# A three-layer graph convolution after a graph block and its norm: weights applied after the neighbour sum, one scaled array kept, four nodes to a partition

## The chip, the cores and the metric

The kernel runs on one core of one Trainium2 chip. The metric is the time of one execution in microseconds of device time. The kernel before took 4035.95 us, the median of three runs (4030.79 to 4044.33).

## The reference

There are 50000 nodes with 256 features, and 50000 edges with 128 features each, sorted by their destination. Two blocks follow each other; only the second is altered in its mathematics.

```
# block 1 (GIN): msg = relu(x[src] + edge_attr @ W_edge + b_edge); agg = segment_sum(msg, dst)
h  = relu(((1 + eps) * x + agg) @ W1 + b1) @ W2 + b2
h  = relu(batch_norm(h) * gamma + beta)
x1 = layernorm(x + h)
# block 2 (GCN): self loops added, deg = number of edges into a node, dinv = deg ** -0.5
norm = dinv[src] * dinv[dst]
def layer(h, W, b):
    h = h @ W.T
    agg = segment_sum(h[src] * norm, dst)
    return relu(agg + b)
h   = layer(layer(layer(x1, W1, b1), W2, b2), W3, b3)
out = layernorm(x1 + h)
```

Everything is float32. Dense products are made from operands that are split into a rounded part and the rest (`_hi`, `_lo`, type fp32r), as three products: hi with hi, lo with hi, hi with lo.

## The kernel before

The nodes are cut into 196 pairs of 256 rows or 98 quads of 512 rows. `gin_pass` and `norm_pass` go by pairs, `gcn_pass` (run twice) and `last_pass` by quads. Each pass is one block in which every engine runs its own program: `pipeline` or `quad_pipeline` calls a `step` for each pair or quad, and `at(k)` in it is the pair or quad that is k steps behind. So the order of the work on an engine is the order of the lines in its `step`, and semaphores tie the engines together.

- SP issues the plain loads and stores. `quad_rows` (L410) says which node lies where: row p of tile j is node j*128 + p of the quad, so that each partition holds four rows from four places of the array.
- POOL gathers. `gather_quads` (L424) issues, for each quad, five indirect DMAs (L435) that fetch the source rows of up to 640 edges, 128 a time, one row of 1 KB to a partition. It waits until the slot of four quads before has been read.
- VectorE makes selection matrices (`select_columns`, L446): a row for each gathered edge, with a one in the column of its destination. The sum over neighbours is then a product on TensorE.
- `norm_pass` (L1070) applies the batch norm, transposes back (L1214), adds x, takes the layer norm, stores x1 (L1131), and multiplies x1 with the first GCN weight (L483, L501), scales it by dinv (L1181) and stores it as `ga` (L1134). Beside that, POOL and TensorE count degrees (L1148, L1203).
- `gcn_pass` (L1316) loads the quad's own rows, adds bias times the root of the degree to them (L1412), transposes them into the sum (L1380), adds the neighbours' rows by selection (L1388, 20 products of up to 384 columns for a quad), takes relu (L1433, L1403), multiplies with the next layer's weight (L1370, 24 products of 256 columns), scales (L1446) and stores.
- `last_pass` (L1453) adds the third layer's neighbours in plain float32 (L1510, L1518), scales and adds the bias (L1534), adds relu of it to x1 (L1548), and takes the layer norm (L1564, L1571, L1591, L1541, L1553, L1585).

In a matrix product the first operand of the call is the one that is loaded into the array ahead of the product (a weight load, PEld in the profile), and the second one streams. In the search for each quad's first edge, before the passes, such a load reads its 98 columns at a step of four floats, since `TILES` is 4:

```
nc.tensor.matmul(found[0:NQ, t, 0:COLS + 3],
                 chosen[:, t:t + NT].rearrange("p (q t) -> p q t", t=TILES)[:, :, 0],
                 rows[:], start=True, stop=True).then_inc(looked, 1)
```

All other loads of the kernel before read neighbouring floats.

Of the kernel before, what the change touches and what calls it, by code (L numbers as in the profile page):

```python
# [20 lines left out]
P = 128  # L21
D = 256
# [3 lines left out]
PAIR = 2 * P  # L26
# [27 lines left out]
QUAD_PEEL = 2  # L54
QUAD_MAX_LAG = 6
# [96 lines left out]
def constants(nc, keep, dram):  # L152

    c = keep
    with ExitStack() as stack:
# [7 lines left out]
        row_i = m.sb("row_number_i", [2, 1], I32)  # L163
        base_i = m.sb("base_i", [P, TABLE_QUADS, BLOCKS], I32)
        row = m.sb("row_number", [2, 1])
        with nc.Block() as block:

            @block.sync
            def _(sp):
# [4 lines left out]
                for name in ("w1", "w2", "g1", "g2", "g3"):  # L174
                    load(c[name][:], dram[name].rearrange("(c p) m -> p c m", p=P))
# [6 lines left out]
            def _(act):  # L182

                for name in ("b_edge", "gb1", "gb2", "gb3"):
                    act.dma_start(c[name][:], dram[name].rearrange("(o d) -> o d", o=1)
                                  .broadcast_to([P, D])).then_inc(c["rows_in"], 16)
# [23 lines left out]
            def _(dve):  # L210
# [5 lines left out]
                nc.vector.memset(c["b_edge2"][:].bitcast(F32), 0.0).then_inc(dve_done, 1)  # L216
                nc.vector.memset(c["starts"][:], 0.0)
# [7 lines left out]
                for name in SPLIT:  # L225
                    nc.vector.tensor_copy(c[name + "_hi"][:], c[name][:]).then_inc(dve_done, 1)
                dve.wait_ge(dve_done, len(SPLIT) + 2)
                for name in SPLIT:
                    nc.vector.tensor_tensor(c[name + "_lo"][:], c[name][:], c[name + "_hi"][:].bitcast(F32),
# [7 lines left out]
                nc.vector.tensor_scalar(row_hi[:], c["b_edge2"][0:2, :].bitcast(F32), row[:, 0:1], None, ALU.mult)\  # L237
                    .then_inc(dve_done, 1)
                dve.wait_ge(dve_done, len(SPLIT) + 5)
                nc.vector.tensor_tensor(c["b_edge2"][0:2, :], pair_b[:], row_hi[:], ALU.subtract)  # L240


def search(nc, keep, dram):
# [4 lines left out]
    with ExitStack() as stack:  # L248
# [23 lines left out]
        dst_in = m.sem("dst_in")  # L272
# [4 lines left out]
        with nc.Block() as block:  # L277

            @block.sync
            def _(sp):  # L280
                sp.dma_start(dst_i[:, 0:COLS], dram["dst"][0:P * COLS].rearrange("(p c) -> p c", p=P))\
                    .then_inc(dst_in, 16)
                sp.dma_start(dst_i[:, COLS:COLS + 2],
                             dram["dst"][COLS:COLS + P * COLS].rearrange("(p c) -> p c", p=P)[:, 0:2])\
                    .then_inc(dst_in, 16)
# [13 lines left out]
            def _(dve):  # L299
# [7 lines left out]
                dve.wait_ge(dst_in, 32)  # L307
# [54 lines left out]
class Quad:  # L362


    def __init__(self, group, place):
        self.group, self.place = group, place
        self.q = group * QUAD_RING + place
        self.slot, self.turn, self.b = place, group, place % 2

# [52 lines left out]

# [20 lines left out]
def select_columns(nc, c, quad, select):  # L443

    for b, (first, end) in enumerate(SPAN):
        last = nc.vector.tensor_scalar(select[:, b, 0:(end - first) * P], c["iota32"][:, first * P:end * P],  # L446
                                       c["place"][:, bass.ds(quad.q, 1), b], None, ALU.is_equal)
    return last
# [47 lines left out]
def dense_rows(nc, out, parts, weight):  # L496

    terms = [(h, a, w) for h in range(2) for a, w in products(parts, weight)]
    for j in range(2):
        for n, (h, a, w) in enumerate(terms):  # L500
            last = nc.tensor.matmul(out[:, j], a[:, h, j * P:(j + 1) * P], w[:, h],  # L501
                                    start=n == 0, stop=n == len(terms) - 1)
    return last


# [17 lines left out]


def layer_stats(nc, rows, stats, stats_steps):

    for j in range(2):
        last = nc.vector.bn_stats(stats[:, j], rows[:, j])
    last.then_inc(stats_steps, 1)


def layer_variance(nc, dve, pair, stats, mv, stats_steps, spare):

    dve.wait_ge(stats_steps, pair.q * 2 + 1)
    nc.vector.memset(spare, 0.0)
    for j in range(2):
        last = nc.vector.bn_aggr(mv[:, j], stats[:, j])
    last.then_inc(stats_steps, 1)


def general_sum(nc, keep, dram, number, source, gin):
# [12 lines left out]
    with ExitStack() as stack:  # L554
# [22 lines left out]
        if gin:  # L577
            hi_i = m.sb("gen_hi_i", [P, 1], I32)
            lo_i = m.sb("gen_lo_i", [P, 1], I32)
            hi = m.sb("gen_hi", [P, 1])  # L580
# [11 lines left out]
        with nc.Block() as block:  # L592
# [60 lines left out]
            def _(dve):  # L653
                fast = dve.value_load(c["fast_i"][0:1, 0:1], min_val=0, max_val=1)
                with dve.If(fast == 0):
# [4 lines left out]
                    with dve.Fori(0, NT) as e:  # L660
# [8 lines left out]
                        if gin:  # L669
                            nc.vector.tensor_scalar(hi_i[:], ids[:, 1:2], 7, None, ALU.arith_shift_right)\  # L670
                                .then_inc(hist_steps, 1)
                            nc.vector.tensor_scalar(lo_i[:], ids[:, 1:2], P - 1, None, ALU.bitwise_and)\
                                .then_inc(hist_steps, 1)
                            dve.wait_ge(hist_steps, e * 7 + 2)
# [1003 lines left out]
```

## Time and profile before

| what | us |
|---|---|
| median of three runs | 4035.95 |
| the profiled execution's own time | 4045.6 |
| its span, first to last instruction | 4043.8 |
| search and constants | 0 to 54 |
| gin_pass | 54 to 1286 |
| batch norm and norm_pass | 1286 to 1910 |
| gcn_pass, first | 1910 to 2640 |
| gcn_pass, second | 2648 to 3370 |
| last_pass | 3377 to 4043 |

The passes follow one another with a barrier between them, so the span is their sum, and each is to be read by itself: the engine that is full differs from pass to pass. Over the whole span TensorE is busy for 91%, VectorE for 86%, GpSimd for 60%, ScalarE for 54%. A busy TensorE is not TensorE at its peak, since its products overlap; for it the distance from start to start is the price.

### The profile page before, as it was taken

The numbers are of one execution on the slowest core, as the hardware profiler recorded it, in microseconds if no ns is written. First come the engines' busy times: TensorE is split into PE (matmuls) and PEld (weight loads), VectorE is DVE, ScalarE is ACT, GpSimd is POOL, SyncE is SP. The second block draws the span as 40 slices with busy tenths as digits, with TensorE's granted clock in tenths as the row PEclk, the third lists the DMA queues.
The fourth block names the chain that finished last, engine by engine and source line by source line (L and its number), as shares of the span: only waits on it lengthen the run. The fifth ranks groups of instructions, "written<-read, shape, count | busy, mean of one in ns | idle before, by whom it ended". The sixth has DMA issues, their size and how long they took to land. (4 is left out here: it accounts for less than half of the span.)

```text
span 4043.8 us, 97888 instructions
## 1 busy us (share of the span) xinstructions
PE 3694.1 (91%) x27650; PEld 3536.5 (87%) x27650; DVE 3468.3 (86%) x9627; ACT 2181.6 (54%) x4634; POOL 2434.4 (60%) x2466
## 2 busy tenths in 40 slices
PE   4999999999996888887899999979999998999998
PEld 4999999999996777777899999979999997888887
DVE  6888888888886999998788888858888886999998
ACT  1565665656664888887455555535555552333333
POOL 4444444444431555453777777767777775777775
PEclk8999999999998999999999999989999998999999
DMA  5555555555551999999677777657776777999998
GB/s 128 160 156 153 151 153 155 159 156 153 154 154 66 328 349 347 347 348 317 189 220 214 221 217 214 203 172 222 218 220 215 218 224 227 322 325 319 319 320 265
DMA packets 861216, 909.25 MB, mean 225 GB/s; under 512 B 144090, under 2 KB 760884, under 8 KB 861108
## 3 DMA queue, kind: packets, MB, share of 16 engines
q1 hardware_dynamic: 763680, 702.33, 53.9%
q0 software_dynamic: 94080, 205.13, 17.9%
q10 hardware_dynamic: 3348, 0.55, 0.1%
q8 instruction: 43, 0.70, 0.1%
q14 instruction: 65, 0.53, 0.0%
HBM read 651.36 MB, written 308.28 MB: 237 GB/s over the span
## 5 line engine op out<-in xcount | busy, mean ns | idle before, releaser
L435 POOL DMA_INDIRECT rows<-ga_scratch,node_i x980 | 1056.5, 1078 | 364.0 <-issue 295.6
L435 POOL DMA_INDIRECT rows<-x_in,node_i x490 | 516.9, 1055 | 664.1 <-DVE raw L990 515.4
L435 POOL DMA_INDIRECT rows<-gb_scratch,node_i x490 | 555.2, 1133 | 174.3 <-issue 148.4
L1388 PE MATMUL gcn_agg_ps<-gcn_select,gcn_rows_hi 128*128 128x256 f32 (+2 forms) x1960 | 558.6, 308 | 13.4 <-DVE gcn_rows_lo L1419 13.4
L1370 PE MATMUL gcn_g_ps<-g_hi,gcn_ht_hi 128*128 128x256 f32 x1568 | 464.6, 296 | 99.2 <-ACT gcn_g L1446 98.8
L1388 PE MATMUL gcn_agg_ps<-gcn_select,gcn_rows_lo 128*128 128x256 f32 (+2 forms) x1960 | 538.5, 303 | 0.0
L1148 POOL TENSOR_SCALAR hot_node<-iota,node_in_tile 128x128 bf16<-128x128 f16 x490 | 301.8, 635 | 368.1 <-PE deg_ps L1203 267.2
L1439 ACT CAST gcn_rows_hi<-rows 128x1280 fp32r<-128x1280 f32 x196 | 248.3, 1267 | 506.3 <-DMA rows<-gb_scratch,node_i 250.3
L1518 PE MATMUL fin_agg_ps<-rows,fin_select 128*128 128x256 f32 x2156 | 485.0, 381 | 6.5 <-DMA rows<-ga_scratch,node_i 6.4
L1518 PEld LDWEIGHTS fin_agg_ps<-rows,fin_select 128*128 128x128 f32 x2156 | 410.6, 191 | 66.6 <-issue 7.3
L1370 PE MATMUL gcn_g_ps<-g_lo,gcn_ht_hi 128*128 128x256 f32 x1568 | 451.4, 288 | 0.0
L1370 PE MATMUL gcn_g_ps<-g_hi,gcn_ht_lo 128*128 128x256 f32 x1568 | 451.1, 288 | 0.0
L1419 DVE TENSOR_TENSOR gcn_rows_lo<-rows,gcn_rows_hi 128x256 fp32r<-128x256 f32 x980 | 345.7, 417 | 87.8 <-ACT gcn_rows_hi L1439 87.1
L902 ACT ACTIVATE h1t_hi<-h1t_ps,b_sb 128x256 fp32r<-128x256 f32 x392 | 164.9, 472 | 470.5 <-issue 355.9
L1370 PEld LDWEIGHTS gcn_g_ps<-g_hi,gcn_ht_hi 128*128 128x128 f32 x1568 | 306.0, 195 | 109.8 <-issue 78.4
L1403 DVE SCALAR_TENSOR_TENSOR gcn_ht_lo<-gcn_agg_ps,gcn_ht_hi 128x1024 fp32r<-128x1024 f32 x196 | 240.0, 1224 | 180.6 <-ACT gcn_ht_hi L1433 179.7
L1388 PEld LDWEIGHTS gcn_agg_ps<-gcn_select,gcn_rows_hi 128*128 128x128 f32 x1960 | 371.8, 190 | 14.3 <-DVE gcn_rows_lo L1419 14.2
L1388 PEld LDWEIGHTS gcn_agg_ps<-gcn_select,gcn_rows_lo 128*128 128x128 f32 x1960 | 372.1, 190 | 0.0
L1412 DVE SCALAR_TENSOR_TENSOR gcn_own_b<-gb_sb,root_degree,gcn_own 128x256 f32<-128x256 f32 x784 | 327.1, 478 | 26.3 <-DMA gcn_own<-gb_scratch 14.5
L1433 ACT ACTIVATE gcn_ht_hi<-gcn_agg_ps 128x1024 fp32r<-128x1024 f32 x196 | 202.4, 1033 | 228.1 <-PE gcn_agg_ps L1388 227.5
L1446 ACT ACTIVATE gcn_g<-gcn_g_ps,one_by_degree 128x256 f32<-128x256 f32 x784 | 306.5, 474 | 3.4 <-PE gcn_g_ps L1370 3.4
L1370 PEld LDWEIGHTS gcn_g_ps<-g_hi,gcn_ht_lo 128*128 128x128 f32 x1568 | 306.1, 195 | 0.0
(175 smaller groups left out, 11425.4 us busy)
## 6 DMA issues: line engine op xcount, KB each, us to landing
own<-x_in SPq DMA_DIRECT2D x196, 256.0 KB
h_scratch<-h2t SPq DMA_DIRECT2D x196, 256.0 KB, 2.2
h2t_in<-h_scratch SPq DMA_DIRECT2D x196, 256.0 KB, 3.9
x_sb<-x_in SPq DMA_DIRECT2D x196, 256.0 KB, 4.6
x_scratch<-x SPq DMA_DIRECT2D x196, 256.0 KB, 4.4
ga_scratch<-g_out SPq DMA_DIRECT2D x196, 256.0 KB, 4.5
gcn_own<-ga_scratch SPq DMA_DIRECT2D x98, 512.0 KB, 5.5
gb_scratch<-gcn_g SPq DMA_DIRECT2D x98, 512.0 KB, 3.5
```

The costliest lines, as they stand in the source:

```text
L435: pool.indirect_dma_start(out=c["rows"][:, slot, b], out_offset=None, in_=source[:, :], in_offset=bass.IndirectOffsetOnAxis(ap=c["node"][: ...
L902: last = nc.scalar.activation(out[:, b, h], h1t_ps[:, h], ACT.Relu, bias=c["b1"][:, h:h + 1])
L1148: last = nc.gpsimd.tensor_scalar(hot_node[:, quad % 2, b], c["iota16"][:, 0:P], node_in_tile[:, quad, b:b + 1], None, ALU.is_equal)
L1370: last = nc.tensor.matmul(g_ps[:, b, j], a[:, h, j * P:(j + 1) * P], w[:, h], start=n == 0, stop=n == len(terms) - 1)
L1388: last = nc.tensor.matmul(agg_ps[:, b, h, first * P:end * P], rows[:, b, k, h * P:(h + 1) * P], select[:, b, k, 0:(end - first) * P], star ...
L1403: nc.vector.scalar_tensor_tensor(out=ht_lo[:, b], in0=agg_ps[:, b], scalar=0.0, in1=ht_hi[:, b].bitcast(F32), op0=ALU.max, op1=ALU.subtrac ...
L1412: last = nc.vector.scalar_tensor_tensor(out=own_b[:, b, j], in0=bias[:], scalar=c["root"][:, quad.tile(j)], in1=own[:, s, j], op0=ALU.mult ...
L1419: last = nc.vector.tensor_tensor(rows_lo[:, b, k], c["rows"][:, s, k], rows_hi[:, b, k].bitcast(F32), ALU.subtract)
L1433: nc.scalar.activation(ht_hi[:, b], agg_ps[:, b], ACT.Relu).then_inc(h_rounded, 1)
L1439: nc.scalar.copy(rows_hi[:, b], c["rows"][:, s]).then_inc(rows_rounded, 1)
L1446: last = nc.scalar.activation(g[:, s, j], g_ps[:, quad.b, j], ACT.Identity, scale=c["dinv2"][:, quad.tile(j)])
L1518: last = nc.tensor.matmul(agg_ps[:, b, j], select[:, b, k, column:column + P], c["rows"][:, s, k], start=False, stop=k == blocks[-1], skip ...
```

## The change

The layer's weight now comes after the sum over neighbours, which the algebra allows: the sum of (h W) over neighbours is (the sum of h) W. So `norm_pass` makes no dense product any more and stores one array only, x1 times dinv; the first `gcn_pass` gathers from that. The dense product of each layer stands behind its own sum, so `last_pass` gets one too, and becomes like `gcn_pass`. The bias is no longer added on VectorE but by a fourth kind of product, the root of the degree (three rows, `root_row`) times the bias (`bias_row`). `last_pass` takes x1 times dinv back by the degree, works on rows scaled by the root of the degree, and lets its layer norm undo the scale: VectorE sums while it adds, ScalarE squares and sums. All quads have four neighbouring nodes to a partition: `quad_rows` is now `(p j) d -> p j d`, a run of 4 KB, and what had been a tile of 128 neighbouring columns is now every fourth column (`tile_columns`). `norm_pass` goes by quads, and `batch_norm_scale` is merged into it. `gin_pass` keeps its work and stores h2 in the quads' order.

```
 def quad_rows(dram, q):
-    return dram[bass.ds(q * QUAD, QUAD), :].rearrange("(j p) d -> p j d", p=P)
+    return dram[bass.ds(q * QUAD, QUAD), :].rearrange("(p j) d -> p j d", j=4)
+def tile_columns(cols, j):
+    return cols.rearrange("p (n j) -> p j n", j=4)[:, j]
+def load_root_rows(sp, c, dram, quad, landed):
+    sp.dma_start(c["root_row"][0:3, quad.slot].bitcast(F32), dram["root_rows"][:, bass.ds(quad.q * QUAD, QUAD)])\
+        .then_inc(landed, 16)
+def sum_columns(nc, c, pe, quad, out, own, rows_hi, rows_lo, select, rows_split, select_done):
+    for h in range(2):
+        for j in range(4):
+            nc.tensor.matmul(tile_columns(out[:, h], j), own[:, s, j, h * P:(h + 1) * P], c["ident"][:],
+                             start=j == 0, stop=False, is_transpose=True, skip_group_check=True)
+    pe.wait_ge(rows_split, quad.done())
+    pe.wait_ge(select_done, quad.done())
...
+def dense_nodes(nc, c, quad, out, parts, weight, layer):
+    for j in range(4):
+        nc.tensor.matmul(out[:, j], c["root_row"][:, quad.slot, j * P:(j + 1) * P], c["bias_row"][:, layer],
+                         start=True, stop=False)
+        terms = [(h, a, w) for h in range(2) for a, w in products(parts, weight)]
+        for n, (h, a, w) in enumerate(terms):
+            last = nc.tensor.matmul(out[:, j], tile_columns(a[:, h], j), w[:, h],
+                                    start=False, stop=n == len(terms) - 1)
...
 # norm_pass, TensorE
-                        for j in range(2):
+                        for j in range(4):
                             for h in range(2):
                                 last = nc.tensor.transpose(z_ps[:, b, j, h * P:(h + 1) * P],
-                                                           zt[:, b, h, j * P:(j + 1) * P], c["ident"][:])
+                                                           tile_columns(zt[:, b, h], j), c["ident"][:])
-                        transpose_rows(nc, c, x1t_ps[:, b], x1[:, pair.slot]).then_inc(x1_turned, 1)
-                        dense_rows(nc, g_ps[:, b], [x1t_hi[:, b], x1t_lo[:, b]], [c["g1_hi"], c["g1_lo"]])\
-                            .then_inc(dense_done, 1)
 # norm_pass, ScalarE
+                            last = nc.scalar.activation(x1[:, s, j], res[:, s, j], ACT.Identity,
+                                                        bias=shift[:, b, j:j + 1], scale=factor[:, b, j:j + 1])
 # last_pass, VectorE
+                            last = nc.vector.scalar_tensor_tensor(
+                                out=res[:, s, j], in0=x1[:, s, j], scalar=c["deg"][:, quad.tile(j)],
+                                in1=h_ps[:, b, j], op0=ALU.mult, op1=ALU.add, accum_out=total[:, b, j:j + 1])
 # last_pass, ScalarE
+                        nc.scalar.activation(h_ps[:, b], h_ps[:, b], ACT.Relu).then_inc(h_ready, 1)
+                        nc.scalar.copy(agg_hi[:, b], agg_ps[:, b]).then_inc(agg_rounded, 1)
+                            last = nc.scalar.activation(spread[:, b, j], res[:, quad.slot, j], ACT.Square,
+                                                        bias=less_mean[:, b, j:j + 1], accum_out=squares[:, b, j:j + 1])
+                        nc.scalar.copy(rows_hi[:, b], c["rows"][:, s]).then_inc(rows_rounded, 1)
```

Three places show how the order moves. First TensorE in `gcn_pass`, at the end of a quad's sum and the begin of a dense product, before:

```order
L1388 MATMUL gcn_agg_ps<-gcn_select,gcn_rows_hi 128x128
L1388 MATMUL gcn_agg_ps<-gcn_select,gcn_rows_lo 128x128
L1370 MATMUL gcn_g_ps<-g_hi,gcn_ht_hi 128x256
L1370 MATMUL gcn_g_ps<-g_hi,gcn_ht_lo 128x256
L1370 MATMUL gcn_g_ps<-g_lo,gcn_ht_hi 128x256
```

and now:

```order
L499 MATMUL gcn_agg_ps<-gcn_select,gcn_rows_hi 128x128
L499 MATMUL gcn_agg_ps<-gcn_select,gcn_rows_lo 128x128
L508 MATMUL gcn_h_ps<-bias_row,root_row 128x256
L512 MATMUL gcn_h_ps<-g_hi,gcn_agg_hi 128x256
L512 MATMUL gcn_h_ps<-g_hi,gcn_agg_lo 128x256
L512 MATMUL gcn_h_ps<-g_lo,gcn_agg_hi 128x256
```

The order is the same; each of a quad's four tiles has one product more, for the bias, and the loads of L512 (of `gcn_agg_hi` and `gcn_agg_lo`) read every fourth float.

Second, VectorE in `gcn_pass`, one quad, before (`own_b` is the sum of own rows and bias, `ht_lo` the rest after rounding the summed rows):

```order
L1403 SCALAR_TENSOR_TENSOR gcn_ht_lo<-gcn_agg_ps,gcn_ht_hi 128x1024
L1412 SCALAR_TENSOR_TENSOR gcn_own_b<-gb_sb,root_degree,gcn_own 128x256 x4
L446 TENSOR_SCALAR gcn_select<-iota,place 128x256
L446 TENSOR_SCALAR gcn_select<-iota,place 128x384 x2
L1419 TENSOR_TENSOR gcn_rows_lo<-rows,gcn_rows_hi 128x256 x5
```

and now:

```order
L1418 TENSOR_TENSOR gcn_agg_lo<-gcn_agg_ps,gcn_agg_hi 128x1024
L482 TENSOR_SCALAR gcn_select<-iota,place 128x256
L482 TENSOR_SCALAR gcn_select<-iota,place 128x384 x2
L482 TENSOR_SCALAR gcn_select<-iota,place 128x128
L1427 TENSOR_TENSOR gcn_rows_lo<-rows,gcn_rows_hi 128x256 x5
```

The four additions of own rows and bias are gone, and nothing stands in their place. Third, ScalarE in `last_pass`, before:

```order
L1591 ACTIVATE fin_sd<-fin_mv,ln_eps 128x4
L1585 ACTIVATE fin_y<-fin_res,fin_shift,fin_rs 128x256 x4
```

and now:

```order
L1610 ACTIVATE fin_h_ps<-fin_h_ps 128x1024
L1616 CAST fin_agg_hi<-fin_agg_ps 128x1024
L1624 ACTIVATE fin_spread,fin_squares<-fin_res,fin_less_mean 128x256 x4
L1632 CAST fin_rows_hi<-rows 128x1280
L1638 ACTIVATE fin_sd<-fin_power 128x4
L1645 ACTIVATE fin_y<-fin_res,fin_shift,fin_rs 128x256 x4
```

The engine had two kinds of work for a quad and now has six, each behind a wait of its own.

## Rows read from the trace of the kernel before

**Rows 1.** Busy time by stretch, one line for a pass; columns named in the first line.
```profile
core 0: us, PE busy (x) PEld busy (x) DVE busy (x) ACT busy (x) POOL busy (x), PEclk, DMA share, GB/s
...
1304.00:1910.00 606.00, 519.31 (x4410) 467.80 (x4410) 581.59 (x2136) 492.92 (x1201) 300.02 (x490) 0.98 1.00 338
1910.00:2640.00 730.00, 661.86 (x5086) 655.81 (x5087) 583.78 (x1470) 361.49 (x584) 561.93 (x490) 0.97 0.68 210
2648.00:3370.00 722.00, 662.60 (x5094) 657.19 (x5095) 583.48 (x1470) 361.70 (x584) 555.19 (x490) 0.97 0.68 212
3377.00:4043.00 666.00, 641.73 (x2940) 560.57 (x2940) 603.02 (x2058) 224.13 (x490) 494.61 (x490) 0.98 0.97 309
```

**Rows 2.** The same view, 100 us in the middle of norm_pass.
```profile
1500.00:1600.00 100.00, 87.54 (x752) 78.77 (x751) 98.28 (x361) 82.99 (x203) 50.94 (x84) 1.00 1.03 347
```

**Rows 3.** Waits in the first gcn_pass: in total, times, longest (us).
```profile
POOL rows L435 <- issue: 147.8, 485, 0.3
...
POOL rows L435 <- DVE gcn_rows_lo L1419: 1.2, 4, 0.3
```

**Rows 4.** Timeline, POOL, one gather of last_pass: start us, us, instruction, idle before.
```profile
3600.99 1.00 POOL L435 DMA_INDIRECT rows<-ga_scratch,node_i  x1 [0.30 <-issue]
```

**Rows 5.** Timeline, weight loads of the first gcn_pass, where each kind of work begins.
```profile
2202.14 0.19 PEld L1370 LDWEIGHTS gcn_g_ps<-g_hi,gcn_ht_hi 128*128 128x128 f32 x1 [2.70 <-ACT gcn_g L1446]
...
2205.02 0.90 PEld L1380 LDWEIGHTS gcn_agg_ps<-ident,gcn_own_b 128*128 128x128 f32 x8
...
2205.89 0.19 PEld L1388 LDWEIGHTS gcn_agg_ps<-gcn_select,gcn_rows_hi 128*128 128x128 f32 x1
...
2208.70 0.19 PEld L1370 LDWEIGHTS gcn_g_ps<-g_hi,gcn_ht_hi 128*128 128x128 f32 x1
```

**Rows 6.** Instructions by line, weight loads: ns min/median/max, first and last start.
```profile
L352 PEld LDWEIGHTS found<-dst_rows,chosen_row x10: 255/286/289, 23.9 to 29.3; 128*98 128x98 f32 x10
...
L359 PEld LDWEIGHTS broken_sum<-nbroken,ones x2: 288/310/333, 35.9 to 36.1; 128*128 128x128 f32 x2
...
L356 PEld LDWEIGHTS start_row<-ident,before x2: 79/80/82, 35.2 to 35.2; 98*1 98x1 f32 x2
...
L1388 PEld LDWEIGHTS gcn_agg_ps<-gcn_select,gcn_rows_hi x1960: 187/188/331, 1926.7 to 3364.3; 128*128 128x128 f32 x196
```

**Rows 7.** Timeline of PE, the search's products and last_pass's; busy time by stretch.
```profile
23.93 6.32 PE L352 MATMUL found<-dst_rows,chosen_row 128*98 128x395 f32 x10 [23.93 <-DVE chosen_row L312]
...
3606.10 4.91 PE L1518 MATMUL fin_agg_ps<-rows,fin_select 128*128 128x256 f32 x22
...
35.10:36.50 1.40, 1.07 (x4) 0.59 (x4) 0.79 (x6) 0.00 (x0) 0.00 (x0) 0.50 0.00 0
```

**Rows 8.** Timeline, ScalarE, in the first gcn_pass and in last_pass.
```profile
2201.97 1.04 ACT L1433 ACTIVATE gcn_ht_hi<-gcn_agg_ps 128x1024 fp32r<-128x1024 f32 x1
2203.36 1.27 ACT L1439 CAST gcn_rows_hi<-rows 128x1280 fp32r<-128x1280 f32 x1 [0.35 <-DMA rows<-ga_scratch,node_i]
2204.53 1.55 ACT L1446 ACTIVATE gcn_g<-gcn_g_ps,one_by_degree 128x256 f32<-128x256 f32 x4
...
3604.59 2.06 ACT L1585 ACTIVATE fin_y<-fin_res,fin_shift,fin_rs 128x256 f32<-128x256 f32 x4
```

**Rows 9.** Timeline, VectorE, in the first gcn_pass and in last_pass.
```profile
2203.04 1.22 DVE L1403 SCALAR_TENSOR_TENSOR gcn_ht_lo<-gcn_agg_ps,gcn_ht_hi 128x1024 fp32r<-128x1024 f32 x1 [0.58 <-ACT gcn_ht_hi L1433]
...
2205.76 1.57 DVE L446 TENSOR_SCALAR gcn_select<-iota,place 128x256 fp32r<-128x256 f32 x5
2207.14 1.76 DVE L1419 TENSOR_TENSOR gcn_rows_lo<-rows,gcn_rows_hi 128x256 fp32r<-128x256 f32 x5
...
3604.69 1.67 DVE L1534 SCALAR_TENSOR_TENSOR fin_agg_ps<-fin_agg_ps,dinv,gb_sb 128x256 f32<-128x256 f32 x4 [0.34 <-PE fin_agg_ps L1518]
```

**Rows 10.** Timeline, VectorE, in norm_pass: the two operations that go, for one pair.
```profile
1500.52 0.72 DVE L1297 TENSOR_SCALAR x<-res,ln_mv,ln_rs 128x256 f32<-128x256 f32 x2
1501.16 0.68 DVE L1305 TENSOR_TENSOR x1t_lo<-x1t_ps,x1t_hi 128x512 fp32r<-128x512 f32 x1
```

More of the change, by code:

```diff
@@ L447, in select_columns @@
                                        c["place"][:, bass.ds(quad.q, 1), b], None, ALU.is_equal)
+    return last
+def sum_columns(nc, c, pe, quad, out, own, rows_hi, rows_lo, select, rows_split, select_done):
+    b, s = quad.b, quad.slot
+    for h in range(2):
[4 more added lines that the diff above has]
+    pe.wait_ge(select_done, quad.done())
+    for k, (first, end) in enumerate(SPAN):
+        for h in range(2):
+            for rows in (rows_hi, rows_lo):
+                last = nc.tensor.matmul(out[:, h, first * P:end * P], rows[:, b, k, h * P:(h + 1) * P],
+                                        select[:, b, k, 0:(end - first) * P], start=False,
+                                        stop=k == BLOCKS - 1 and rows is rows_lo, skip_group_check=True)
+    return last
+def dense_nodes(nc, c, quad, out, parts, weight, layer):
[6 more added lines that the diff above has]
+                                    start=False, stop=n == len(terms) - 1)
     return last
@@ L1164, in step @@
-                    if pair := at(2):
-                        b, s = pair.slot % 2, pair.slot
-                        act.wait_ge(loaded[s], pair.landed(2))
-                        if pair.has(2):
-                            act.wait_ge(z_turned, pair.before(2))
+                    if (quad := at(5)) and quad.place == 0:
+                        act.wait_ge(deg_steps, quad.group * DEG_STEPS + 1)
+                        nc.scalar.activation(root[:], c["deg"][:, bass.ds(quad.group * GROUP_TILES, GROUP_TILES)],
+                                             ACT.Sqrt).then_inc(rooted, 1)
@@ L1313, in _ @@
-                pipeline(dve, step)
-def gcn_pass(nc, keep, dram, name, source, target, bias, weight):
+                    if (quad := at(5)) and quad.place == 0:
+                        degree(quad)
+                    if quad := at(5):
+                        b = quad.b
+                        dve.wait_ge(sd_ready, quad.done())
+                        nc.vector.reciprocal(rs[:, b], sd[:, b]).then_inc(rs_ready, 1)
+                    if quad := at(3):
+                        b, s = quad.b, quad.slot
+                        dve.wait_ge(z_turned, quad.done())
+                        dve.wait_ge(loaded[s], quad.landed(2))
+                        if quad.has(QUAD_RING):
+                            dve.wait_ge(x1_ready, quad.before(QUAD_RING))
+                        nc.vector.tensor_tensor(res[:, s], z_ps[:, b], own[:, s], ALU.add).then_inc(res_added, 1)
@@ new lines, in step @@
+                    if quad := at(5):
+                        b = quad.b
+                        dve.wait_ge(rs_ready, quad.done())
+                        dve.wait_ge(deg_steps, (quad.group + 1) * DEG_STEPS)
+                        if quad.has(2):
+                            dve.wait_ge(x1_ready, quad.before(2))
+                        nc.vector.tensor_tensor(factor[:, b], rs[:, b], c["dinv"][:, bass.ds(quad.q * 4, 4)], ALU.mult)\
+                            .then_inc(scale_ready, 1)
+                    if quad := at(3):
+                        b = quad.b
+                        dve.wait_ge(res_added, quad.done())
+                        for j in range(4):
+                            last = nc.vector.bn_stats(stats[:, b, j], res[:, quad.slot, j])
+                        last.then_inc(stats_done, 1)
@@ L1318, in gcn_pass @@
+                quad_pipeline(dve, step)
+                dve.wait_ge(rows_rounded, 1)
+                nc.vector.tensor_tensor(row_lo[0:parts], row_ps[0:parts], row_hi[0:parts].bitcast(F32), ALU.subtract)\
+                    .then_inc(rows_split, 1)
+def gcn_pass(nc, keep, dram, name, source, target, layer, weight):
     c = keep
@@ L1363, in step @@
                         b = quad.b
[L1364 removed]
+                        pe.wait_ge(agg_split, quad.done())
                         if quad.has(2):
[L1366 to L1371 removed]
@@ L1574, in _ @@
+                    if quad := at(1):
+                        b, s = quad.b, quad.slot
+                        dve.wait_ge(rows_rounded, quad.done())
+                        for k in range(BLOCKS):
+                            last = nc.vector.tensor_tensor(rows_lo[:, b, k], c["rows"][:, s, k],
+                                                           rows_hi[:, b, k].bitcast(F32), ALU.subtract)
+                        last.then_inc(rows_split, 1)
                 quad_pipeline(dve, step)
```

678 lines of the change are left out of this document (331 added, 347 removed).

## The prediction

> **What bounds the kernel now.** I read the busy time by stretch first, since the passes do not overlap. In norm_pass the DMA engines are full (share 1.00, 338 GB/s) and VectorE is busy for 582 of 606 us [rows 1]; in its middle that is 1.03 at 347 GB/s and 98% [rows 2]. In the two gcn_passes neither is: TensorE is busy for 662 of 730 and 722 us, the DMA engines for 0.68 [rows 1]. There the waits tell more: GpSimd waits for a free slot for 1.2 us in all, and 485 times for 0.3 us with nothing to wait for, its own step from one gather to the next [rows 3]. With 561.93/490 = 1.15 us a gather [rows 1] that is 5 x 1.45 = 7.24 us a quad, and 98 quads are 710 of the pass's 730 us: GpSimd paces it. TensorE is close behind: the loads show 2.88 us for the dense product (24 products, 0.12 each), 0.87 for eight transposes (0.109 each), 2.81 for the sum, together 6.56 [rows 5]. In last_pass three engines are level: a gather takes 1.00 + 0.30 us [rows 4], so 6.5 us a quad, TensorE is busy for 642 of 666 us, and the DMA share is 0.97 [rows 1].
>
> **norm_pass: shorter.** It loses one of four arrays that it moves: for a quad three of 512 KB stay, 1.573 MB. At the 347 GB/s of its middle [rows 2] that is 4.53 us, 98 x 4.53 = 444 us, with some 14 us of start and end as now (196 pairs x 1.049 MB at 347 GB/s are 592 of the 606 us). The turning and storing of the root rows comes behind the last quad, an estimate of 6 us: a few instructions and one store. So 464 for 606 us, **-142 us**. The rate is uncertain. The 4 KB runs can only help: runs of 1 KB alone give 309 GB/s at a share of 0.97 [rows 1], a quarter of the bytes in runs of 2 KB gives 347 at 1.03 [rows 2]. Taken as a fixed part and a part by bytes, these make about 470 GB/s of 4 KB runs, an estimate; then VectorE is next. It is busy for 2.97 us a pair (582/196) and loses 0.72 and 0.68 [rows 10], so some 3.2 us a quad and 0.9 of small operations on four columns, 4.1 us, 402 us in all: -184 us. On the other side, waits between more dependent steps could hold it at 5.0 us a quad: -96 us. I take the measured rate. The transposes L1214 now read every fourth column, but TensorE has room here. The merged batch norm is costed at nothing: its two long operations stand where they stood.
>
> **gcn_passes: TensorE's loads.** The four additions of bias leave VectorE, which was not the bound, so that gives nothing. TensorE gets four bias products a quad, 4 x 0.12 = 0.48 us, in all 7.04. That is still below the gathers' 7.24. The order shows nothing else; but the loads of the 24 dense products now step by four floats, and so do the writes of the eight transposes. The trace has one load with that step, L352 in the search: 98 columns, 255 ns for the first of them, before anything else ran. Beside it stand a load of 128 neighbouring columns at 288 ns and one of a single column at 79 [rows 6]. So a stepped column costs (255 - 79)/97 = 1.81 ns, a neighbouring one (288 - 79)/127 = 1.65 ns. All three ran at the lower of TensorE's two clock levels, 1.2 GHz: the granted clock of the latter two is 0.50, and the search's products cost 632/395 = 1.6 ns a column against 223/256 = 0.87 in last_pass [rows 7]. At 2.4 GHz a load of neighbours takes 188 ns in all [rows 6] and 109 from start to start [rows 5], so its price follows the clock, 0.86 ns a column. Whether the stepped one follows too is what decides this change, and no row shows it at 2.4 GHz. Bounds: 109 ns a load, if it follows the clock; 128 x 1.81 = 232 ns if what held it at 1.81, above its neighbour's 1.65, is the reading itself. I take 232: it is the only rate at which the trace shows such a read, and it already lies 10% above the clock's share. Loads follow one another, so 232 is then the distance between the dense products.
>
> A quad then takes 24 x 0.232 + 0.48 + 0.87 + 2.81 = 9.73 us on TensorE, above all else. 98 x 9.73 + 20 of start and end = 973 us: **+243 us** for the first pass, **+251** for the second. What was in front, the gathers, then waits for slots.
>
> The Trainium skill, SBUF — State Buffer, Specifications (TRN2), speaks against this part: a line is 16 bytes, full bandwidth needs at least two hits in a line, and each cross to a new line pays. With four floats of step every read is in a new line. It agrees with the 1.81 against 1.65 [rows 6]. By that page the loads must be slower and the forecast stands; by the clock alone the first rival would.
>
> **last_pass.** It gets the same TensorE work, 9.73 us a quad for 6.57 now, and a longer tail: behind the last sum come the rounding, a dense product and the squares, some 8 us more than now. 98 x 9.73 + 30 = 984 us for 666: **+318 us**. The other engines stay below 9.73: ScalarE has 1.04 (relu) + 1.04 + 1.27 (roundings) + 2.06 (output) [rows 8] and four squares with one operand from memory, between 1.55 (L1446, one such operand) and 2.06 (L1585, two): 6.96 to 7.47 us and the small root. VectorE has 1.22 + 1.57 + 1.76 + 1.67 = 6.22 [rows 9] and four small ones. SP gets one more short DMA a quad in three passes, behind loads that are issued four quads ahead; I cost it at nothing, and even 0.4 us a quad would vanish beside TensorE's 9.73.
>
> gin_pass and the setup keep their work; nothing there.
>
> **Sum.** 4045.6 (the profiled execution's own time) + 243 + 251 + 318 - 142 = 4716 us. That execution stands 10 us above the median of the runs, so 4706. Its own range: with stepped columns at 1.65 ns the three passes lose 50 us each of this, 4556; with the transposes' writes half as slow again it is 4834. By 1.73 ns, the figure for one hopping source in the Trainium skill, Vector Engine (DVE) Microarchitecture Reference, Measured stream behaviour on trn2, it would be near 4630, an estimate for another engine's port.
>
> **Rivals.** *The loads follow the clock (ends on the other side).* Then TensorE needs 7.04 us a quad in the gcn_passes and the gathers still pace them at 7.24: no change there. last_pass is paced by four engines near 7: ScalarE up to 7.5 with its root, TensorE 7.04, the gathers at the price of gcn_pass, since the splitting of gathered rows comes with them. 98 x 7.5 + 30 = 765, +99. With -142 that is 4003, or 3993 on the median: faster, and with the bounds of norm_pass 3930 to 4060. For it speaks that all contiguous loads halve with the clock; against it the 10%. The point: from (7.24 - 4.16)/24 = 0.128 us a load on, TensorE paces the gcn_passes; from about 0.136 (7.42 us a quad, some +20 in each gcn_pass beside the +99) the losses reach norm_pass's 142 us.
>
> *The stepped write costs, the loads do not.* Eight transposes a quad write every fourth float into PSUM, of which no row has a price; below, nothing; above, I bound it by twice the 0.87 us. At twice, TensorE needs 7.91 us: 795 us a gcn_pass, +65 and +73, last_pass 805, +139; 4181, or 4171 on the median.
> The Trainium skill, Advanced Engine Details and Errata, PSUM Cachelines, has that any access that is not contiguous slows products a good deal. By that rule this rival holds at least as a part; no row here shows it.
>
> **Chances.** 0.54 for the forecast, 0.28 for the loads that follow the clock, 0.14 for the write, 0.04 for what lies between or elsewhere. A measurement of this kernel tells 0.3% (12 us) from no change. Faster: 0.22 of the first rival (its upper part is not) and 0.02, so 0.24; same 0.04; slower 0.72. The range 3970 to 4810 leaves out the low part of the first rival (0.08) and the high part of the forecast (0.08), and some of the rest.
>
> **What would show it.** In the changed kernel: loads of L512 from start to start near 0.23 us, not 0.12, and longer than the 188 ns of L499 beside them; a quad every 9.7 us in the gcn_passes, GpSimd waiting for slots instead of pacing; last_pass near 980 us; norm_pass near 464 us with the DMA share near 1. The forecast is wrong if L512's loads stay at 190 ns; and the price is wrong, with the mechanism right, if they lie between.

## The result, and the profile after

The changed kernel takes 4728.28 us, the median of eight runs (4725.33 to 4731.32); the kernel before took 4035.54 beside it (eight runs). The ratio is **1.171, 95% interval 1.170 to 1.173**: slower, and 22 us above the forecast of 4706. The profiled execution took 4724.1 us, 678.5 more than the one of before.

Busy time by stretch, in the changed kernel, one line for batch norm with norm_pass, the two gcn_passes and last_pass, and one for 100 us in the middle of norm_pass:

```profile
core 0: us, PE busy (x) PEld busy (x) DVE busy (x) ACT busy (x) POOL busy (x), PEclk, DMA share, GB/s
1286.00:1768.00 482.00, 208.48 (x1278) 182.50 (x1278) 363.64 (x1464) 362.22 (x715) 287.06 (x490) 0.57 0.88 322
...
1500.00:1600.00 100.00, 48.54 (x300) 42.58 (x300) 76.84 (x317) 78.24 (x156) 67.71 (x117) 0.60 0.94 346
1768.00:2749.00 981.00, 963.27 (x5488) 962.67 (x5488) 420.71 (x1078) 357.90 (x588) 495.69 (x490) 0.99 0.46 158
2749.00:3730.00 981.00, 962.43 (x5488) 961.83 (x5488) 420.54 (x1078) 358.00 (x588) 494.95 (x490) 0.99 0.46 158
3730.00:4722.00 992.00, 962.95 (x5488) 962.35 (x5488) 609.29 (x2254) 710.07 (x1568) 497.18 (x490) 0.98 0.63 208
```

Set against [rows 1, 2], the account closes. Batch norm and norm_pass take 482 us where they took 624 (1286 to 1910): -142. From there to the start of last_pass it is 1962 us (1768 to 3730) for 1467 (1910 to 3377): +495. last_pass takes 992 for 666: +326. Together 679. In the last three TensorE is busy for 963 us of 981 to 992, and nothing else comes near: it was at 662 of 730, 663 of 722 and 642 of 666.

The timeline of the weight loads in the first gcn_pass of the changed kernel, over one quad and at the same place as [rows 5], says why:

```profile
2199.45 0.89 PEld L492 LDWEIGHTS gcn_agg_ps<-ident,gcn_own 128*128 128x128 f32 x8
2200.31 0.19 PEld L499 LDWEIGHTS gcn_agg_ps<-gcn_select,gcn_rows_hi 128*128 128x128 f32 x1
...
2203.11 0.19 PEld L508 LDWEIGHTS gcn_h_ps<-bias_row,root_row 128*128 128x128 f32 x1
2203.23 0.31 PEld L512 LDWEIGHTS gcn_h_ps<-g_hi,gcn_agg_hi 128*128 128x128 f32 x1
2203.44 0.33 PEld L512 LDWEIGHTS gcn_h_ps<-g_hi,gcn_agg_lo 128*128 128x128 f32 x1
2203.68 0.33 PEld L512 LDWEIGHTS gcn_h_ps<-g_lo,gcn_agg_hi 128*128 128x128 f32 x1
...
2204.61 0.21 PEld L508 LDWEIGHTS gcn_h_ps<-bias_row,root_row 128*128 128x128 f32 x1
...
2208.96 0.33 PEld L512 LDWEIGHTS gcn_h_ps<-g_lo,gcn_agg_hi 128*128 128x128 f32 x1
2209.24 0.89 PEld L492 LDWEIGHTS gcn_agg_ps<-ident,gcn_own 128*128 128x128 f32 x8
```

A quad goes from 2199.45 to 2209.24: 9.79 us. The transposes (0.86) and the sum (2.80) are as they were. The dense product went from 2.88 to 6.13 us (2203.11 to 2209.24), as its stepped loads now start 0.21 to 0.24 us apart; a load takes 330 ns beside the 190 of the neighbouring columns in L499. The gathers then wait for slots, as this line of POOL's waits in the first gcn_pass shows, where it was 1.2 us [rows 3]:

```profile
POOL rows L471 <- DVE gcn_rows_lo L1427: 295.8, 83, 3.7
```

### The profile page after: what moved, and what is told of

Same layout as the page of the kernel before. It is cut to its first block and busy times, and to the rows that moved or that the text cites. A ratio compares the mean times of both kernels' runs of the same rounds, so it can differ in the third digit from the quotient of the medians.

```text
span 4722.3 us, 95283 instructions
## 1 busy us (share of the span) xinstructions
PE 4302.7 (91%) x27850; PEld 4262.3 (90%) x27850; DVE 2920.2 (62%) x8362; ACT 2524.5 (53%) x5223; POOL 2296.5 (49%) x2466
## 5 line engine op out<-in xcount | busy, mean ns | idle before, releaser
L1418 DVE TENSOR_TENSOR gcn_agg_lo<-gcn_agg_ps,gcn_agg_hi 128x1024 fp32r<-128x1024 f32 x196 | 240.0, 1225 | 1055.9 <-ACT gcn_agg_hi L1441 1055.9
L1441 ACT CAST gcn_agg_hi<-gcn_agg_ps 128x1024 fp32r<-128x1024 f32 x196 | 198.5, 1013 | 1172.3 <-PE gcn_agg_ps L499 1172.3
L471 POOL DMA_INDIRECT rows<-ga_scratch,node_i x490 | 495.0, 1010 | 485.6 <-DVE gcn_rows_lo L1427 295.7
L471 POOL DMA_INDIRECT rows<-x_scratch,node_i x490 | 495.7, 1012 | 458.6 <-DVE gcn_rows_lo L1427 295.8
L512 PE MATMUL gcn_h_ps<-g_hi,gcn_agg_lo 128*128 128x256 f32 x1568 | 624.5, 398 | 0.0
L512 PE MATMUL gcn_h_ps<-g_lo,gcn_agg_hi 128*128 128x256 f32 x1568 | 623.5, 398 | 0.0
L512 PE MATMUL gcn_h_ps<-g_hi,gcn_agg_hi 128*128 128x256 f32 x1568 | 623.3, 398 | 0.0
L499 PE MATMUL gcn_agg_ps<-gcn_select,gcn_rows_hi 128*128 128x256 f32 (+2 forms) x1960 | 558.6, 308 | 11.5 <-DVE gcn_rows_lo L1427 11.5
L499 PE MATMUL gcn_agg_ps<-gcn_select,gcn_rows_lo 128*128 128x256 f32 (+2 forms) x1960 | 538.5, 303 | 0.0
L512 PEld LDWEIGHTS gcn_h_ps<-g_hi,gcn_agg_lo 128*128 128x128 f32 x1568 | 521.6, 333 | 0.0
L512 PEld LDWEIGHTS gcn_h_ps<-g_lo,gcn_agg_hi 128*128 128x128 f32 x1568 | 520.0, 332 | 0.0
L512 PEld LDWEIGHTS gcn_h_ps<-g_hi,gcn_agg_hi 128*128 128x128 f32 x1568 | 502.3, 320 | 0.0
L499 PEld LDWEIGHTS gcn_agg_ps<-gcn_select,gcn_rows_hi 128*128 128x128 f32 x1960 | 371.6, 190 | 12.3 <-DVE gcn_rows_lo L1427 12.3
L499 PEld LDWEIGHTS gcn_agg_ps<-gcn_select,gcn_rows_lo 128*128 128x128 f32 x1960 | 372.0, 190 | 0.0
L1454 ACT ACTIVATE gcn_h<-gcn_h_ps,one_by_degree 128x256 f32<-128x256 f32 x784 | 308.8, 484 | 16.4 <-PE gcn_h_ps L512 16.4
L512 PE MATMUL fin_h_ps<-g_hi,fin_agg_lo 128*128 128x256 f32 x784 | 312.3, 398 | 0.0
```

The lines of the kernel that those rows point to most:

```text
L471: pool.indirect_dma_start(out=c["rows"][:, slot, b], out_offset=None, in_=source[:, :], in_offset=bass.IndirectOffsetOnAxis(ap=c["node"][: ...
L499: last = nc.tensor.matmul(out[:, h, first * P:end * P], rows[:, b, k, h * P:(h + 1) * P], select[:, b, k, 0:(end - first) * P], start=Fals ...
L512: last = nc.tensor.matmul(out[:, j], tile_columns(a[:, h], j), w[:, h], start=False, stop=n == len(terms) - 1)
L1418: nc.vector.tensor_tensor(agg_lo[:, b], agg_ps[:, b], agg_hi[:, b].bitcast(F32), ALU.subtract)\
L1441: nc.scalar.copy(agg_hi[:, b], agg_ps[:, b]).then_inc(agg_rounded, 1)
L1454: last = nc.scalar.activation(h[:, s, j], h_ps[:, quad.b, j], ACT.Relu, scale=c["dinv2"][:, quad.tile(j)])
```

## The experiments

Each time is a median, with its ratio to the kernel before, run beside it. The kernel before had a median of 4056 us beside neighbour_loads, step_two, neighbour_writes and tile_order, 4046 beside step_three, step_eight, before_stepped and norm_short_runs, 4034 beside turned_copies, no_bias and late_degree, and 4035 beside later_scale; differences of a few us between versions are read within such a group, or from their profiles.

### One: the step of the dense loads

Three kernels change only what L512 loads; a fourth puts the step into the kernel before.

**neighbour_loads**

```diff
-            last = nc.tensor.matmul(out[:, j], tile_columns(a[:, h], j), w[:, h],
+            last = nc.tensor.matmul(out[:, j], a[:, h, j * P:(j + 1) * P], w[:, h],
```

> The dense products load 128 neighbouring columns instead of every fourth; the rows of the output come in another order, the work is the same. If the stepped loads are the whole price: L512 from start to start 0.12 us instead of 0.233, TensorE 7.0 us a quad, each gcn_pass 700 to 735 us, last_pass 700 to 770 us, the kernel 3930 to 4010 us. If it is the stepped write of the transposes or the bias products: L512's pitch may fall but the kernel stays above 4500 us. A value between would say that two parts share the price.

Measured: 3925.1 us, 0.968 (0.966 to 0.970). The step alone accounts for the whole loss and a little more. Two of its loads, one behind the other, are 0.12 us apart:

```profile
2203.01 0.19 PEld L512 LDWEIGHTS gcn_h_ps<-g_hi,gcn_agg_lo 128*128 128x128 f32 x1
2203.13 0.19 PEld L512 LDWEIGHTS gcn_h_ps<-g_lo,gcn_agg_hi 128*128 128x128 f32 x1
```

Its stretches, the two gcn_passes and last_pass:

```profile
1768.00:2500.00 732.00, 690.87 (x5500) 689.64 (x5501) 435.88 (x1092) 361.88 (x590) 543.90 (x501) 0.97 0.65 217
2500.00:3210.00 710.00, 688.53 (x5486) 687.45 (x5484) 429.89 (x1074) 360.03 (x588) 532.91 (x491) 0.98 0.65 220
3210.00:3924.00 714.00, 692.58 (x5480) 689.66 (x5480) 613.90 (x2246) 691.68 (x1567) 493.48 (x480) 0.99 0.83 283
```

**before_stepped** (in the kernel before, L1370)

```diff
-    last = nc.tensor.matmul(g_ps[:, b, j], a[:, h, j * P:(j + 1) * P], w[:, h],
+    cols = a[:, h].rearrange("p (n o) -> p o n", o=4)[:, j]
+    last = nc.tensor.matmul(g_ps[:, b, j], cols, w[:, h],
```

> The kernel before, and only the loads of the dense product of its two gcn_passes step by four floats; the rows of the output come in another order, the work is the same. If the step alone is the price: TensorE 24 x 0.233 + 0.87 + 2.81 = 9.27 us a quad, 929 us a pass for 730 and 722, so 4036 + 406, near 4440 us. If it needs something else of the change (bias products, layout): within 20 us of the kernel before.

Measured: 4460.3 us, 1.103 (1.101 to 1.105). The step needs nothing else of the change. The same stretch view gives its two gcn_passes, for 730 and 722 us:

```profile
1910.00:2860.00 950.00, 923.05 (x5104) 922.05 (x5104) 580.88 (x1479) 357.61 (x588) 521.78 (x496) 0.98 0.54 164
2860.00:3790.00 930.00, 919.40 (x5088) 919.21 (x5088) 574.46 (x1461) 357.68 (x588) 510.48 (x485) 0.99 0.54 163
```

**step_two**, **step_three**, **step_eight** (one of the three lines for `cols` each)

```diff
-    last = nc.tensor.matmul(out[:, j], tile_columns(a[:, h], j), w[:, h],
+    cols = a[:, h, (j // 2) * 2 * P:(j // 2 + 1) * 2 * P].rearrange("p (n o) -> p o n", o=2)[:, j % 2]
+    cols = a[:, h, bass.ds(j if j < 3 else P, P, step=3)]
+    cols = a.rearrange("p h (n o) -> p o (h n)", o=8)[:, 4 * h + j]
+    last = nc.tensor.matmul(out[:, j], cols, w[:, h],
```

> The dense products load every second column; the rows of the output come in another order. If the price comes from a new line of 16 bytes with each column (step four), step two has two columns in each line and is free: pitch 0.12 us, the kernel as with neighbouring columns, 3930 to 4010. If any step costs the same: pitch 0.233, 4725 us. If the price goes with the bytes spanned: pitch near 0.155, TensorE 24 x 0.155 + 4.2 = 7.9 us a quad, 795 us a pass, the kernel near 4150.

> The dense products load every third column; rows of the output come from the wrong columns, the work is the same. If each line of 16 bytes that a load touches costs 1.82 ns (233 ns over 128 lines at step four), step three touches 96 lines: 0.175 us from start to start, TensorE 24 x 0.175 + 4.16 = 8.36 us a quad, 840 us a pass, the kernel near 4300 us. If anything above step two costs in full: 0.233, 4725 us. If only a step that is a multiple of 16 bytes costs: 0.12, 3930 us.

> The dense products load every eighth column (over both halves of the sums); the rows of the output come from the wrong columns, the work is the same. If lines of 16 bytes are counted, 128 columns are 128 lines as at step four: 0.233 us, 4725 us. If the price goes with the bytes spanned it doubles: 0.466 us, TensorE 15.3 us a quad, 1500 us a pass, the kernel near 6370 us.

Measured: 3933.4, 4314.1 and 4775.7 us, that is 0.970 (0.968 to 0.972), 1.067 (1.064 to 1.069) and 1.181 (1.178 to 1.183). Timelines of the loads, two to five loads apart, of step two, three and eight in this order:

```profile
2200.00 0.20 PEld L513 LDWEIGHTS gcn_h_ps<-g_hi,gcn_agg_hi 128*128 128x128 f32 x1
...
2200.59 0.19 PEld L513 LDWEIGHTS gcn_h_ps<-g_lo,gcn_agg_hi 128*128 128x128 f32 x1
```

```profile
2407.47 0.26 PEld L513 LDWEIGHTS gcn_h_ps<-g_hi,gcn_agg_hi 128*128 128x128 f32 x1
...
2408.34 0.26 PEld L513 LDWEIGHTS gcn_h_ps<-g_lo,gcn_agg_hi 128*128 128x128 f32 x1
```

```profile
2404.14 0.34 PEld L512 LDWEIGHTS gcn_h_ps<-g_hi,gcn_agg_lo 128*128 128x128 f32 x1
...
2404.62 0.34 PEld L512 LDWEIGHTS gcn_h_ps<-g_hi,gcn_agg_hi 128*128 128x128 f32 x1
```

From start to start that is 0.118 us at step two, 0.174 at three, 0.24 at eight, beside 0.12 for neighbours and 0.235 at four. Counted in lines of 16 bytes, 128 columns touch 64, 96 and 128 of them at steps two, three and four: 0.174/96 = 1.81 ns a line, 0.235/128 = 1.84, and 64 x 1.82 = 0.116, no longer than the product beside it. A price by the bytes spanned is ruled out by step eight, a price of any step at all by step two. That is what the Trainium skill has under SBUF — State Buffer, Specifications (TRN2): two hits in a line are enough for full bandwidth, and step two, with two, costs 8 us in the whole kernel. Why step eight costs 2% more a load than step four (340 for 333 ns) is open.

### Two: the other step, in PSUM

**neighbour_writes** (L492)

```diff
-            nc.tensor.matmul(tile_columns(out[:, h], j), own[:, s, j, h * P:(h + 1) * P], c["ident"][:],
+            nc.tensor.matmul(out[:, h, j * P:(j + 1) * P], own[:, s, j, h * P:(h + 1) * P], c["ident"][:],
```

> The transposes write 128 neighbouring columns of PSUM instead of every fourth, the dense loads stay stepped; a node's own row is so added to another node's sum, the work is the same. If stepped writes cost nothing: eight transposes take 0.87 to 0.89 us as now and the kernel 4725 us within 15. If they cost (second rival): the eight take less, by 0.1 us or more, and the kernel loses 30 us or more.

Measured: 4730.0 us for the changed kernel's 4728, and in the loads' timeline the eight transposes take the same 0.89 us:

```profile
2202.85 0.89 PEld L492 LDWEIGHTS gcn_agg_ps<-ident,gcn_own 128*128 128x128 f32 x8
```

The second rival is out. The rule on PSUM that gave it (the Trainium skill, Advanced Engine Details and Errata, PSUM Cachelines) doesn't show for these transposes of 128 columns.

### Three: two versions with the same output and neighbouring loads

**tile_order** has the quad's columns by tile in PSUM already.

```diff
-    nc.tensor.matmul(tile_columns(out[:, h], j), own[:, s, j, h * P:(h + 1) * P], c["ident"][:],
+    nc.tensor.matmul(out[:, h, j * P:(j + 1) * P], own[:, s, j, h * P:(h + 1) * P], c["ident"][:],
...
-    last = nc.tensor.matmul(out[:, h, first * P:end * P],
+    last = nc.tensor.matmul(out[:, h].rearrange("p (j n) -> p j n", j=4)[:, :, first * 32:end * 32],
...
-    last = nc.vector.tensor_scalar(select[:, b, 0:(end - first) * P], c["iota32"][:, first * P:end * P],
+    last = nc.vector.tensor_scalar(select[:, b, 0:(end - first) * P].rearrange("p (j n) -> p j n", j=4),
+                                   c["by_tile"][:, :, first * 32:end * 32],
...
-    last = nc.tensor.matmul(out[:, j], tile_columns(a[:, h], j), w[:, h],
+    last = nc.tensor.matmul(out[:, j], a[:, h, j * P:(j + 1) * P], w[:, h],
```

> The columns of a quad stand in PSUM by tile, four runs of 128: the transposes write neighbours, the sum writes four runs of 64 or 96 columns (512 bytes x 4 apart in the row), its select matrix is made in that order from a second table of numbers, and the dense products load neighbours. The output is the same. If the stepped load is the price and runs of 64 columns cost nothing in PSUM: as with neighbouring loads, 3930 to 4010 us, below the kernel before (4036). If runs in PSUM cost: L499 takes longer than 0.113 and 0.178 us from start to start, and with half as much again the sum is 4.2 us, TensorE 8.4 us a quad, about 4400 us.

Measured: 3927.1 us, 0.968 (0.967 to 0.970): faster than the kernel before, and within 2 us of neighbour_loads, so writing the sum in four runs costs nothing.

**turned_copies** reads PSUM with the step instead, in the copies on ScalarE and (likewise) VectorE.

```diff
-    nc.scalar.copy(agg_hi[:, b], agg_ps[:, b])
+    nc.scalar.copy(agg_hi[:, b].rearrange("p h (j n) -> p h j n", j=4),
+                   agg_ps[:, b].rearrange("p h (n j) -> p h j n", j=4))
```

> The changed kernel with its columns in PSUM as they are, and the two copies out of PSUM (agg_hi on ScalarE, agg_lo on VectorE) read every fourth column and write by tile, so that the dense products load neighbours; the output is the same. If these engines read with a step at their usual price: as in tile order, 3920 to 3940 us. If a step costs them as much again (1.0 and 1.2 us a quad): nothing in the gcn_passes where both have room, and in last_pass ScalarE 7.06 + 1.0 us a quad, 100 us more, the kernel near 4025.

Measured: 3926.2 us, 0.973 (0.971 to 0.975). Groups of instructions by line, mean ns of one behind the comma:

```profile
L1423 DVE TENSOR_TENSOR gcn_agg_lo<-gcn_agg_ps,gcn_agg_hi 128x1024 fp32r<-128x1024 f32 x196 | 239.9, 1224 | 486.5 <-ACT gcn_agg_hi L1447 484.0 <-issue 2.6
...
L1447 ACT CAST gcn_agg_hi<-gcn_agg_ps 128x1024 fp32r<-128x1024 f32 x196 | 199.0, 1015 | 595.8 <-PE gcn_agg_ps L499 595.6
```

In the changed kernel these took 1225 and 1013 ns with no step: the same step of four floats costs these engines nothing in PSUM, where in SBUF it doubles the distance between TensorE's loads.

**no_bias** (tile_order without L508) asks what stands behind TensorE then.

```diff
-    nc.tensor.matmul(out[:, j], c["root_row"][:, quad.slot, j * P:(j + 1) * P], c["bias_row"][:, layer],
-                     start=True, stop=False)
```

> The version in tile order without the four bias products of each quad (the output lacks the bias of the three layers). TensorE's 7.05 us a quad fall to 6.57. If TensorE alone holds the gcn_passes: 47 us less in each, last_pass as now where ScalarE is as busy, the kernel near 3830. If the gathers stand right behind (1.09 + 0.30 us, five a quad: 6.95): 10 us less in each, ScalarE holds last_pass, the kernel 3900 to 3915. If nothing changes (3927), TensorE does not hold these passes at all.

Measured: 3905.6 us, 0.968 (0.966 to 0.969), 21 us less than turned_copies beside it. The gathers stand right behind, as expected: ScalarE waits for them in the second gcn_pass, for 24.0 us in tile_order and now for nine times that.

```profile
ACT gcn_rows_hi L1448 <- DMA rows<-ga_scratch,node_i: 216.4, 89, 4.9
```

So the bias on TensorE costs some 20 us once the loads are mended, not the 3 x 47 of its own busy time.

### Four: what holds norm_pass

**norm_short_runs** (x and x1 of norm_pass)

```diff
-    return dram[bass.ds(q * QUAD, QUAD), :].rearrange("(p j) d -> p j d", j=4)
+    return dram[bass.ds(q * QUAD, QUAD), :].rearrange("(j p) d -> p j d", p=P)
```

> The changed kernel, and in norm_pass x is read and x1 written in runs of 1 KB (128 rows of a tile by partition) instead of 4 KB; rows are scaled by another node's degree and added to another node's row, the work is the same. If the bytes set norm_pass and the runs don't matter: the rate stays near 345 GB/s and the kernel within 15 us of 4728. If the runs of 4 KB carry the rate: it falls towards the 309 GB/s of last_pass before, 98 x 1.573 MB are 499 us for 446, the kernel 40 to 55 us longer.

Measured: 4725.0 us, 1.168 (1.166 to 1.170): no difference. The length of the runs doesn't matter, though those of 1 KB raise the share of the DMA engines. Its middle, against 0.94 at 346 GB/s above:

```profile
1500.00:1600.00 100.00, 49.64 (x304) 43.80 (x303) 77.94 (x320) 80.17 (x160) 66.03 (x115) 0.57 1.01 348
```

With 4 KB the share is lower by 0.07 and norm_pass is no shorter. Something else than the engines' share may hold it, and VectorE's wait in 300 us of it (1400 to 1700), in the changed kernel, was the suspect:

```profile
DVE shrunk L1279 <- ACT root L1184: 42.6, 16, 4.3
```

**late_degree** (tile_order; in VectorE's step the degrees and the factor move behind the statistics)

```diff
-                    if (quad := at(5)) and quad.place == 0:
-                        degree(quad)
...
                        last.then_inc(stats_done, 1)
+                    if (quad := at(5)) and quad.place == 0:
+                        degree(quad)
+                    if quad := at(5):
...
+                        nc.vector.tensor_tensor(factor[:, b], rs[:, b], c["dinv"][:, bass.ds(quad.q * 4, 4)], ALU.mult)\
```

> The version in tile order, and in norm_pass the degrees of a group are worked out behind the sum and the statistics of the quad that VectorE has at that time, not ahead of them; the output is the same. In the changed kernel VectorE waited there for ScalarE's root, 42.6 us in 300 us of norm_pass, while the DMA engines showed a share of 0.94. If these waits hold norm_pass: the waits shrink to under 15 us in 300, the DMA share rises towards 1, and norm_pass loses up to 6% of 446 us, 15 to 27 us; the kernel 3900 to 3912 us against 3927. If DMA holds it at 346 GB/s whatever the share shows: within 6 us of 3927.

**later_scale** (tile_order; so for `degree`, `rs`, `factor`, `shift` and, on ScalarE, x1; SP's store of x1 moves from `at(6)` to `at(7)`)

```diff
-                    if quad := at(5):
-                        b = quad.b
+                    if quad := at(6):
+                        b = quad.slot
```

> The version in tile order, and in norm_pass the root of the degrees, the factor, the shift and the scaled output come one quad later, with four buffers in place of two for the five small arrays between them, so that ScalarE has a whole step for the group's root before VectorE asks for it; the output is the same. If the wait for the root (45.0 us in 300 on VectorE) holds norm_pass: it goes, the DMA share rises from 0.94 towards 1.0 and norm_pass loses 15 to 27 us, the kernel 3900 to 3912 us against 3927. If the DMA engines hold it at 346 GB/s: within 6 us of 3927, and VectorE waits elsewhere. If the order of the work between VectorE and ScalarE holds it as it did in the run before, another wait of the same size stands in its place, with the DMA share at 0.94 or below.

Measured: 3939.1 us, 0.976 (0.975 to 0.978), and 3991.7 us, 0.989 (0.988 to 0.991): both longer than tile_order's 3927, by 12 and 65 us (the first also by 13 than turned_copies beside it). Neither case expected for late_degree came; later_scale came out as its third case, another wait in place of the first. VectorE's waits in the same 300 us, and the stretch, of late_degree and then of later_scale:

```profile
DVE res L1304 <- PE z_ps L1240: 41.3, 15, 2.9
...
1400.00:1700.00 300.00, 136.53 (x814) 118.42 (x812) 233.79 (x943) 232.93 (x461) 182.96 (x315) 0.59 0.91 331
```

```profile
DVE res L1306 <- ACT x L1210: 46.5, 43, 1.6
DVE res L1306 <- PE z_ps L1240: 40.5, 14, 2.9
...
1400.00:1700.00 300.00, 119.87 (x734) 104.59 (x735) 201.56 (x840) 211.38 (x413) 162.46 (x281) 0.59 0.81 297
```

The wait for the root is gone in both, and another of its size or twice its size stands in its place: the sum with x waits for the transposes, or for ScalarE to have read the slot four quads before. The DMA rate follows, 343 to 331 and 297 GB/s. So the order of the work between VectorE, ScalarE and TensorE can set this pass's pace, with the DMA engines short of full. What norm_pass would take without such waits was not reached by either version, and stays open. So does whether such a wait sets the pace of the changed kernel itself, where ScalarE waits in the same 300 us for the loads too (4.3 us in late_degree):

```profile
ACT zt L1192 <- DMA x_sb<-x_in: 21.0, 20, 2.3
```

## Why the prediction was right or wrong, point by point

*The loads.* The likeliest case came, by the mechanism that it named: the distance between the dense products is set by the reading of their loads, 235 ns where 232 was forecast. The step series fits the line of 16 bytes as what is counted, and the same step in the kernel before shows that nothing else of the change is needed. The figure itself was carried over from one load of another kind [rows 6]: of a plain float32 product, and at the lower clock level, while L512's operands are fp32r and ran at the higher one only. That the search ran at the lower level rests on the pace of its products [rows 7]; the granted clock of its stretch, the third figure from the end, reads 1.00, which the prediction leaves out and which that pace speaks against:

```profile
23.90:30.30 6.40, 6.32 (x10) 2.73 (x10) 1.02 (x3) 0.00 (x0) 0.00 (x0) 1.00 0.00 0
```

And the plain transposes of norm_pass, with the same step, do get cheaper at the higher level (see the last section). That 1.81 and 1.84 ns a column agree is measured; that one price holds for both kinds of load and at both levels is not shown, so the closeness of 232 to 235 is in part luck. The 1.73 ns of the Trainium skill, Vector Engine (DVE) Microarchitecture Reference, Measured stream behaviour on trn2, for another engine, lay further off than the trace's own 1.81 (near 4630 for 4728).

*The quad.* 9.73 forecast, 9.79 measured: the bias products come to 0.52 for 0.48, the rest is in the loads. Passes of 973, 973 and 984 us became 981, 981 and 992, with the gaps between them included that were 8 and 7 us before; that is the whole miss of 8 us between the sum's 4716 and the 4724.1 of the profiled execution. The other 14 of the 22 us are the 10 subtracted for the median, which here lies 4 above the profiled execution.

*norm_pass.* The term of -142 us came out to the microsecond: the rate in its middle is 346 GB/s where 347 was taken. The reason given for that rate, DMA engines that are full, is not borne out. Their share is 0.94 there, not 1.03 [rows 2], and runs of 4 KB, which could "only help", gave nothing that a measurement tells (4728 against 4725). late_degree and later_scale ran the pass at 331 and 297 GB/s, which is 4.75 and 5.30 us a quad of 1.573 MB, so there the waits between dependent steps set the pace, the prediction's other bound at 5.0. Whether they also do at the changed kernel's 4.55 is open: a limit on the bytes isn't excluded either, as the kernel before, the changed one and norm_short_runs, with different orders of work or runs, all come to 346 to 348 GB/s. The number held; that it held for the reason given isn't shown, and it may be chance.

*The rivals.* The first, loads at the clock's price, was made true by hand in neighbour_loads: 3925 us, where the rival said 3993. Its mechanism was right and two sizes were off. The gathers were put at 1.15 us as in the gcn_pass before and took 1.09 (532.91 us for 491), so that TensorE, at 688.53/98 = 7.03 us a quad, paces the passes, and not POOL at 7.24. And ScalarE in last_pass was put at up to 7.5 us a quad and needs 7.06 (691.68/98): 714 us for 765. Why a gather became shorter was not tried. The second rival, the stepped write, is out by experiment two.

## What to carry to other kernels

When a layout changes, look for the operand that TensorE loads by columns: where it is read at a step of three floats or more and the loads are back to back, price it by the 16-byte lines it touches (1.82 ns each here, for fp32r), and turn the data earlier, in the copy out of PSUM or in the product that writes it, where the step was free here. A saving in one pass (142 us) is easily less than the same small price paid 24 times a quad in three others. And equal rates of the DMA engines before and after don't show that the engines set the pace: see whether their share is full, and change the runs and the order of the work one at a time.

## What was not expected of the hardware

**Transposes pay at most half.** L1237 in norm_pass also loads every fourth float. Where the clock was at its full level (window 1329.40 to 1330.40, granted clock 1.00), and where it was at the lower one:

```profile
1329.40 1.03 PEld L1237 LDWEIGHTS z_ps<-ident,zt 128*128 128x128 f32 x8 [1.97 <-ACT zt L1192]
```

```profile
1312.70 1.58 PEld L1237 LDWEIGHTS z_ps<-ident,zt 128*128 128x128 f32 x8
```

Eight take 1.03 us, some 0.12 from start to start, against 0.235 for the products' loads (type fp32r) with the same step; eight with neighbouring columns take 0.90 [rows 5]. So a line costs these plain float32 transposes 0.93 ns at most, half of 1.82. At the lower level the step costs them nothing: eight with neighbouring columns take 1.57 us there (L492 at 1775.85, granted clock 0.50), beside 1.58. The runs don't show why.

**TensorE's clock fell in norm_pass.** The mean granted clock is 0.57 there in the changed kernel, for 0.98 [rows 1]; TensorE has no dense product left in this pass and is busy for 208 of 482 us. At the lower level, 1.2 GHz, the eight transposes take 1.58 us instead of 1.03, in the very chain that VectorE waits for in late_degree and later_scale. No run separates its share of those waits.

**A share is not a rate.** norm_pass moves 346 GB/s at a share of 0.94 in runs of 4 KB and 348 at 1.01 in runs of 1 KB, in the same time.
